# An attention stage: the maxima's three parts made by VectorE one head sooner, their rows sent behind the exponentials, the condition column read in place

## Chip, cores, metric

One core of one Trainium2 chip. The metric is the device time of one execution in microseconds (us), lower is better.

## What is computed

A batch of 8 sequences of 512 rows with 256 columns goes through two halves. The first adds to x an attention over a conditioned x:

```python
dg, db, ug, ub = (conditions @ w for w in (down_gamma, down_beta, up_gamma, up_beta))
w_down = down_project[None] * dg[:, None] + db[:, None]
w_up = up_project[None] * ug[:, None] + ub[:, None]
h = relu(x @ w_down) @ w_up + x                      # per sequence
xn = (h - mean(h)) * rsqrt(var(h) + 1e-5) * gamma + beta
q, k, v = split(xn @ w_qkv.T, 3)                     # 16 heads of 16 columns
sim = where(causal_mask, -big, (q * 16 ** -0.5) @ k.T)
x = x + concat_heads(softmax(sim) @ v)
```

The second half (a low-rank conditioned linear layer and a mixture of 8 experts, two of them chosen per row, beside a shared expert) adds its result to x. The change does not touch it.

## The kernel before

The attention stage (`attention`) is written as a queue by hand for each engine, with semaphores between them. All five queues walk over `STEPS`: step s is one head (128 heads, 16 to a sequence). Four heads are a group (`GH = 4`).

For head s TensorE makes the scores by query row (`scores(s)`, three banks `s_b`), and VectorE takes the negated maximum of each row (`maxima(s)`, four reductions). `LAG = 8` steps later TensorE makes the same scores by key (`scores_by_key(s - 8)`, three banks `t_b`), with the maxima subtracted inside the matmul: three extra rows of `qs` hold the maxima of the group, split in three bf16 parts, against three rows of ones in `ks`. ScalarE takes the exponentials (`exponentials`), GpSimd clears what lies in the future (`clear_future`). When a group of four is complete (`weighed(s)`, every fourth step, s divisible by 4) TensorE multiplies with the values (`weigh_group`), into the bank `ot_b`. One step later ScalarE copies `ot_b` to `ot` (the value copy), TensorE transposes it back into `ot_b` (`fold_group`), VectorE divides by the sums (`normalise`), and GpSimd adds to x (`add_heads`).

The maxima get into `qs` like this: `shift_turn` (TensorE transposes the group's 16 columns of maxima into the projection bank `proj_b`), `shift_split` of VectorE (first part, remainder), `shift_split` of GpSimd (second and third part, `shift_done`), `shift_rows` of ScalarE (three small transfers of 4 KB to rows of `qs`, `shift_in`). `shift_of(s)` says in which step: before, the group of heads 4q to 4q + 3 is turned in step 4q + 5, and ScalarE sends the rows at the head of its step 4q + 6, ahead of its exponentials. The rows are needed by `scores_by_key` in TensorE's step 4q + 8.

Between these the projections of the next sequence are spread over the 16 steps (`PROJECT`, `at_step`). Modulo 16 they stand in: QK0 step 1, QK1 2, MD 3 (weights of the down projection from the condition), MU 4, DN 5, UP0 6, UP1 7, QK2 8, V0 9, V1 10, QK3 11, LN and XH 12, XT0 13, XT1 15. All of them and `shift_turn` share the one bank `proj_b`: each waits for `proj_free` of the one before, which ScalarE or VectorE sends when it has read the bank. Of a QK projection ScalarE makes the first bf16 part, VectorE the remainder, GpSimd the other two parts (L393, L397). TensorE's order within a step is: scores, scores by key, fold, projections, turn, weighing. The matmuls MD (L523) and MU (L526) read the condition of the sequence from a column `cond_cur` that GpSimd copies (L434) in its own step 3, behind what its queue holds from the steps ahead.

SyncE moves the parts of a half sequence out and back in as `qs` and `ks` (1.5 MB a half), loads the transposed x for the next DN, fills a buffer in DRAM, and in the last sequence loads `w_dec` for the second half (L337).

Of the kernel before, what the change touches and what calls it, by code (L numbers as in the profile page):

```python
# [15 lines left out]
P = 128  # L16
# [113 lines left out]
def attention(nc, ctx, k, x, x_t, cond_t, mod_w, down, up, gamma, beta, wqkv_t, w_dec):  # L130
# [3 lines left out]
    GH = 4  # L134
# [28 lines left out]
    causal = sb("causal", [P, P], BF16)  # L163
    cond_cur = sb("cond_cur", [P, 1])
    modw = sb("modw", [P, NMOD])
# [9 lines left out]
    def carve(words):  # L175
# [38 lines left out]
        sem(n) for n in ("made", "ident_ready", "mask_ready", "spare_made"))  # L214
    cond_in, cond_ready, mod_mul, wmod_ready = (
        sem(n) for n in ("cond_in", "cond_ready", "mod_mul", "wmod_ready"))
    proj_full, proj_free = sem("proj_full"), sem("proj_free")
# [22 lines left out]
    def shift_of(s):  # L240

        q, left = divmod(s - GH - 1, GH)
        return q if left == 0 and 0 <= q < HEADS // GH else None
# [21 lines left out]
    with nc.Block() as block:  # L265
# [76 lines left out]
        def _(pool):  # L342
# [20 lines left out]
                   channel_multiplier=1).then_inc(spare_made, 1)  # L363
            pool.wait_ge(cond_in, 16)
            pool.wait_ge(consts_in, 4 * 16)
# [33 lines left out]

            def shift_split(q):  # L400

                pool.wait_ge(proj_free, proj(q, "SH") + 1)
                g.tensor_copy(shift_p[:, q % 2, 1, :], shift_r[:, q % 2, :]).then_inc(shift_second, 1)  # L403
                pool.wait_ge(shift_second, q + 1)
                g.tensor_tensor(shift_p[:, q % 2, 2, :], shift_r[:, q % 2, :], shift_p[:, q % 2, 1, :], ALU.subtract
                                ).then_inc(shift_done, 1)

            def clear_future(g):
# [19 lines left out]
            for s in STEPS:  # L428
                for n, name in at_step[s]:
                    if name == "MD":  # L430

                        if n > 0:
                            pool.wait_ge(proj_full, proj(n - 1, "MU") + 1)
                        g.tensor_copy(cond_cur[:], condt[:, n:n + 1]).then_inc(cond_ready, 1)  # L434
                    project(n, name)
                if shift_of(s) is not None:
                    shift_split(shift_of(s))
                if 0 <= s - LAG < HEADS:
                    clear_future(s - LAG)
                if weighed(s - 1) is not None:  # L440
                    add_heads(weighed(s - 1))


        @block.tensor
        def _(pe):
# [68 lines left out]
            def project(n, name):  # L514
# [6 lines left out]
                if name == "MD":  # L521
                    pe.wait_ge(cond_ready, n + 1)
                    last = nc.tensor.matmul(proj_b[:, 0:2 * HID], cond_cur[:].broadcast_to([P, P]),  # L523
                                            modw[:, 0:2 * HID], start=True, stop=True)
                elif name == "MU":
                    last = nc.tensor.matmul(proj_b[:, 0:2 * D], cond_cur[:].broadcast_to([P, P]),  # L526
                                            modw[:, 2 * HID:NMOD], start=True, stop=True)
# [34 lines left out]
            for s in STEPS:  # L562
                if 0 <= s < HEADS:
                    scores(s)
                if 0 <= s - LAG < HEADS:
                    scores_by_key(s - LAG)
                if weighed(s - 1) is not None:
                    fold_group(weighed(s - 1))
                for n, name in at_step[s]:
                    project(n, name)  # L570
                if shift_of(s) is not None:
                    shift_turn(shift_of(s))
                if weighed(s) is not None:
                    weigh_group(weighed(s))
# [3 lines left out]
        def _(act):  # L578
# [51 lines left out]

            for s in STEPS:
                if weighed(s - 1) is not None:

                    act.wait_ge(pv_done, weighed(s - 1) + 1)
                    nc.scalar.activation(ot[:], ot_b[:], ACT.Copy).then_inc(ot_ready, 1)  # L635
                if s > STEPS[0] and shift_of(s - 1) is not None:
                    shift_rows(shift_of(s - 1))
                if 0 <= s - LAG < HEADS:
                    exponentials(s - LAG)
                for n, name in at_step[s]:  # L640
                    project(n, name)
# [3 lines left out]
        def _(dve):  # L645
# [17 lines left out]
            def shift_split(q):  # L663
                dve.wait_ge(proj_full, proj(q, "SH") + 1)

                since(dve, shift_in[q % 2], 16 * SHIFT * (q // 2))
                since(dve, shift_done, q - 1)
                v.tensor_copy(shift_p[:, q % 2, 0, :], proj_b[0:GH * NQ, 0:P]).then_inc(shift_first, 1)
                dve.wait_ge(shift_first, q + 1)
                v.tensor_tensor(shift_r[:, q % 2, :], proj_b[0:GH * NQ, 0:P], shift_p[:, q % 2, 0, :], ALU.subtract  # L670
                                ).then_inc(proj_free, 1)

            def project(n, name):
# [41 lines left out]
            for s in STEPS:  # L715
# [6 lines left out]
                for n in normal:  # L722
                    project(n, "LN")
                if weighed(s - 1) is not None:
                    normalise(weighed(s - 1))
                for n, name in at_step[s]:
# [922 lines left out]
```

## Time and profile before

| | us |
|---|---|
| median of 3 runs (lowest, highest) | 1068.68 (1065.85, 1074.32) |
| profiled execution | 1075.73 |
| its span, first to last instruction | 1074.0 |
| TensorE matmuls busy | 785.8 (73%) |
| VectorE | 533.2 (50%) |
| GpSimd | 424.0 (39%) |
| ScalarE | 421.1 (39%) |

The span is the profiled execution from its first to its last instruction. The attention stage takes some 690 us of it. Busy times are of that one execution; the issue of transfers and waiting are not busy. Waits are put down to the engine that released them last; "issue" as a releaser says that the profile shows none, which includes time in which the engine's sequencer issues a transfer or waits ahead of one. L numbers are lines of the kernel before. Q behind an engine's name (ACTq, SPq) is its sequencer. In a view of stretches the brackets hold instructions, PEclk is the clock granted to TensorE as a share of 2.4 GHz, and DMA the mean busy share of the transfer engines.

### The profile page before, as it was taken

What the parts mean: (1) busy time and instruction counts of PE and PEld (TensorE: products, weight loads), DVE (VectorE), ACT (ScalarE), POOL (GpSimd) and SP (SyncE); (2) the same over time, 40 slices, a digit from 0 to 9 for tenths busy, and PEclk for the clock granted to TensorE, in tenths of its full rate; (3) what the DMA queues carried; (4) which work ended last, traced back from release to release, by engine and by line L of the source; (5) the groups of instructions that cost most, each with busy time, mean ns of one, the idle gap of its engine ahead of it and who ended that gap; (6) DMA issues with size and microseconds to landing.
All of it is one profiled execution on the core that took longest, in us unless ns stands there. A gap on an engine that the chain in (4) does not pass through costs nothing. (4 is left out here: it accounts for less than half of the span.)

```text
span 1074.0 us, 15057 instructions
## 1 busy us (share of the span) xinstructions
PE 785.8 (73%) x4892; PEld 479.4 (45%) x4892; DVE 533.2 (50%) x1198; ACT 421.1 (39%) x934; POOL 424.0 (39%) x679
## 2 busy tenths in 40 slices
PE   2466877887869779779778677787878359999940
PEld 0223433443434434334334333353467348888830
DVE  5214554554545545535553553156467226666645
ACT  1111242434443343434433345263466136666620
POOL 1213234433343343343343223264477724444420
PEclk9666898988988979889889788896979759999975
DMA  6046342443334154153424700251200013333359
GB/s 222 28 80 143 55 83 71 75 75 80 75 60 109 46 113 71 45 109 60 82 63 80 205 4 2 63 172 46 90 23 24 25 48 89 94 90 92 92 170 339
DMA packets 82357, 93.79 MB, mean 87 GB/s; under 512 B 39087, under 2 KB 71000, under 8 KB 79082
## 3 DMA queue, kind: packets, MB, share of 16 engines
q1 hardware_dynamic: 69482, 76.69, 30.8%
q0 software_dynamic: 5504, 11.54, 3.0%
q10 hardware_dynamic: 7296, 4.59, 1.3%
q8 instruction: 43, 0.70, 0.3%
q14 instruction: 32, 0.26, 0.1%
HBM read 61.73 MB, written 30.67 MB: 86 GB/s over the span
## 5 line engine op out<-in xcount | busy, mean ns | idle before, releaser
L659 DVE TENSOR_REDUCE nmax<-s_b 128x1 f32<-128x512 f32 (+3 forms) x512 | 213.8, 478 | 151.9 <-PE s_b L464 151.9
L587 ACT ACTIVATE probs_t<-t_b 128x512 f32<-128x512 f32 (+1 forms) x384 | 172.7, 537 | 188.8 <-issue 127.8
L1377 PE MATMUL ebank<-ew_hi,split 128*128 (+1 forms) x624 | 151.8, 306 | 12.2 <-DVE x L1551 6.4
L477 PE MATMUL t_b<-qs,ks 99*128 99x512 bf16 (+3 forms) x512 | 109.0, 326 | 46.7 <-ACT probs_t L587 32.6
L460 PE MATMUL s_b<-ks,qs 96*128 96x512 bf16 (+3 forms) x512 | 127.9, 324 | 6.2 <-DVE nmax L659 5.9
L1377 PEld LDWEIGHTS ebank<-ew_hi,split 128*128 128x128 f32 (+1 forms) x624 | 108.7, 193 | 29.6 <-issue 19.6
L501 PE MATMUL ot_b<-probs_t,vh 128*32 128x512 f32 (+3 forms) x1024 | 100.5, 543 | 27.8 <-POOL probs_t L418 23.4
L1354 POOL DMA_INDIRECT yr_d<-arena x72 | 69.0, 959 | 98.5 <-DVE arena L1581 96.4
L415 POOL TENSOR_SCALAR_AFFINE_SELECT probs_t<-probs_t 128x384 f32<-128x384 f32 x128 | 66.3, 518 | 88.8 <-ACT probs_t L587 88.8
L464 PE MATMUL s_b<-causal,ident_b 128*128 128x128 bf16 x512 | 100.3, 232 | 0.0
L393 POOL TENSOR_TENSOR arena<-arena,zeros 128x512 bf16<-128x512 f32 x32 | 33.2, 1038 | 161.7 <-DVE arena L699 161.7
L1377 PE MATMUL ebank<-ew,split 128*128 (+1 forms) x312 | 89.0, 285 | 0.0
L477 PEld LDWEIGHTS t_b<-qs,ks 99*128 99x128 bf16 x512 | 46.2, 103 | 94.8 <-ACT probs_t L587 59.2
L501 PEld LDWEIGHTS ot_b<-probs_t,vh 128*32 128x32 f32 x1024 | 36.5, 129 | 100.4 <-issue 78.6
L460 PEld LDWEIGHTS s_b<-ks,qs 96*128 96x128 bf16 x512 | 53.2, 104 | 61.4 <-issue 24.7
L1347 POOL DMA_INDIRECT disp_d<-zr,slot_i x64 | 66.9, 1045 | 19.4 <-issue 19.4
L551 PE MATMUL proj_b<-arena,wqkv 128*128 128x512 f32 x128 | 68.3, 659 | 5.9 <-ACT vh L619 2.1
L699 DVE SCALAR_TENSOR_TENSOR arena<-proj_b,arena 128x512 f32<-128x512 f32 x32 | 22.1, 692 | 94.6 <-ACT arena L611 94.6
L1581 DVE TENSOR_SCALAR arena<-ebank,arena 128x256 f32<-128x256 f32 x72 | 34.9, 484 | 53.4 <-PE ebank L1377 53.4
L1377 PEld LDWEIGHTS ebank<-ew,split 128*128 128x128 f32 (+1 forms) x312 | 60.7, 195 | 0.3
L635 ACT ACTIVATE ot<-ot_b 128x512 f32<-128x512 f32 x32 | 19.1, 597 | 102.0 <-PE ot_b L501 102.0
L403 POOL CAST shift_p<-shift_r 16x128 bf16<-16x128 f32 x32 | 8.9, 279 | 126.4 <-DVE shift_r L670 126.4
(191 smaller groups left out, 1332.3 us busy)
## 6 DMA issues: line engine op xcount, KB each, us to landing
stack_d<-arena SPq DMA_DIRECT2D x16, 768.0 KB, 4.2
qs<-stack_d SPq DMA_DIRECT2D x96, 128.0 KB, 4.4
arena<-yr_d SPq DMA_DIRECT2D x16, 512.0 KB, 10.2
arena<-in_w_dram SPq DMA_DIRECT2D x9, 704.0 KB, 4.3
ks<-stack_d SPq DMA_DIRECT2D x16, 384.0 KB, 7.8
arena<-disp_d SPq DMA_DIRECT2D x36, 128.0 KB, 2.6
arena<-in_x_t_dram SPq DMA_DIRECT2D x8, 512.0 KB, 5.5
ks<-stack_d SPq DMA_DIRECT2D x16, 256.0 KB, 8.7
```

The source lines that it names most:

```text
L415: g_.affine_select(out=first, in_=first, compare_op=ALU.is_ge, fill=0.0, base=0, pattern=[[0, 3], [1, P]], channel_multiplier=-1).then_inc ...
L460: nc.tensor.matmul(s_b[u][:, at:at + (qt + 1) * P], qs[0:KROWS, ring(g), g % HALF, qt * P:(qt + 1) * P], ks[0:KROWS, ring(g), g % HALF, 0: ...
L464: last = nc.tensor.matmul(s_b[u][:, at + qt * P:at + (qt + 1) * P], ident_b[:], causal[:], start=False, stop=True)
L477: last = nc.tensor.matmul(t_b[u][:, at:at + S - kt * P], ks[:, ring(g), g % HALF, kt * P:(kt + 1) * P], qs[:, ring(g), g % HALF, kt * P:S] ...
L501: last = nc.tensor.matmul(ot_b[j * COL:(j + 1) * COL, kt * P:S], vh[b % 2][:, kt, gp * GH + j, :], probs_t[:, group % 2, j, first:first + ...
L551: last = nc.tensor.matmul(proj_b[:], wqkv[:, kd, at:at + P], xnt[:, kd, :], start=kd == 0, stop=kd == KD - 1)
L587: nc.scalar.activation(probs_t[:, group % 2, g % GH, u * S:u * S + m], t_b[u][:, 0:m], ACT.Exp).then_inc(exp_done, 1)
L659: v.tensor_reduce(nmax[:, g // GH % 2, g % GH * NQ + qt:g % GH * NQ + qt + 1], s_b[u][:, at:at + (qt + 1) * P], AX_X, ALU.max, negate=True ...
L1347: g.indirect_dma_start(out=k.disp_d[:, :], out_offset=bass.IndirectOffsetOnAxis(ap=slot_i[:, t, j:j + 1], axis=0), in_=zr[:, t, j, :], in_ ...
L1354: g.indirect_dma_start(out=k.yr_d[:, :], out_offset=bass.IndirectOffsetOnAxis(ap=index, axis=0), in_=y[:, q % YRING, :], in_offset=None).t ...
L1377: last = nc.tensor.matmul(y_b(n), h(c, m), w[0:m, bass.ds(e, 1), c, :].rearrange("p a n -> p (a n)"), start=c == 0 and i == 0, stop=c == F ...
L1581: v.tensor_scalar(y[:, q % YRING, :], y_b(NT + q), rows[:, q % RROWS, 0, ZW - 1:ZW], None, ALU.mult).then_inc(ey_ready, 1)
```

## The change

`shift_of` makes a group's turn one step earlier, in step 4q + 4. VectorE makes all three parts, GpSimd none. In ScalarE's queue the exponentials come first in a step, then the value copy, then the rows of the group turned one step before. TensorE folds behind the projections and the turn instead of ahead of them; `normalise` and `add_heads` come one step later. MD and MU read the column from the loaded conditions, and the copy with its semaphores is gone.

```diff
     def shift_of(s):
-        q, left = divmod(s - GH - 1, GH)
+        q, left = divmod(s - GH, GH)
         return q if left == 0 and 0 <= q < HEADS // GH else None
...
         @block.gpsimd
-            pool.wait_ge(cond_in, 16)
             pool.wait_ge(consts_in, 4 * 16)
...
-            def shift_split(q):
-
-                pool.wait_ge(proj_free, proj(q, "SH") + 1)
-                g.tensor_copy(shift_p[:, q % 2, 1, :], shift_r[:, q % 2, :]).then_inc(shift_second, 1)
-                pool.wait_ge(shift_second, q + 1)
-                g.tensor_tensor(shift_p[:, q % 2, 2, :], shift_r[:, q % 2, :], shift_p[:, q % 2, 1, :], ALU.subtract
-                                ).then_inc(shift_done, 1)
...
             for s in STEPS:
                 for n, name in at_step[s]:
-                    if name == "MD":
-
-                        if n > 0:
-                            pool.wait_ge(proj_full, proj(n - 1, "MU") + 1)
-                        g.tensor_copy(cond_cur[:], condt[:, n:n + 1]).then_inc(cond_ready, 1)
                     project(n, name)
-                if shift_of(s) is not None:
-                    shift_split(shift_of(s))
                 if 0 <= s - LAG < HEADS:
                     clear_future(s - LAG)
-                if weighed(s - 1) is not None:
-                    add_heads(weighed(s - 1))
+                if weighed(s - 2) is not None:
+                    add_heads(weighed(s - 2))
...
         @block.tensor
                 if name == "MD":
-                    pe.wait_ge(cond_ready, n + 1)
-                    last = nc.tensor.matmul(proj_b[:, 0:2 * HID], cond_cur[:].broadcast_to([P, P]),
+                    pe.wait_ge(cond_in, 16)
+                    last = nc.tensor.matmul(proj_b[:, 0:2 * HID], condt[:, n:n + 1].broadcast_to([P, P]),
                                             modw[:, 0:2 * HID], start=True, stop=True)
                 elif name == "MU":
-                    last = nc.tensor.matmul(proj_b[:, 0:2 * D], cond_cur[:].broadcast_to([P, P]),
+                    last = nc.tensor.matmul(proj_b[:, 0:2 * D], condt[:, n:n + 1].broadcast_to([P, P]),
                                             modw[:, 2 * HID:NMOD], start=True, stop=True)
...
-                if weighed(s - 1) is not None:
-                    fold_group(weighed(s - 1))
                 for n, name in at_step[s]:
                     project(n, name)
                 if shift_of(s) is not None:
                     shift_turn(shift_of(s))
+                if weighed(s - 1) is not None:
+                    fold_group(weighed(s - 1))
                 if weighed(s) is not None:
                     weigh_group(weighed(s))
...
         @block.scalar
             for s in STEPS:
+                if 0 <= s - LAG < HEADS:
+                    exponentials(s - LAG)
                 if weighed(s - 1) is not None:
                     act.wait_ge(pv_done, weighed(s - 1) + 1)
                     nc.scalar.activation(ot[:], ot_b[:], ACT.Copy).then_inc(ot_ready, 1)
-                if s > STEPS[0] and shift_of(s - 1) is not None:
+                if shift_of(s - 1) is not None:
                     shift_rows(shift_of(s - 1))
-                if 0 <= s - LAG < HEADS:
-                    exponentials(s - LAG)
                 for n, name in at_step[s]:
                     project(n, name)
...
         @block.vector
             def shift_split(q):
...
-                since(dve, shift_done, q - 1)
                 v.tensor_copy(shift_p[:, q % 2, 0, :], proj_b[0:GH * NQ, 0:P]).then_inc(shift_first, 1)
                 dve.wait_ge(shift_first, q + 1)
                 v.tensor_tensor(shift_r[:, q % 2, :], proj_b[0:GH * NQ, 0:P], shift_p[:, q % 2, 0, :], ALU.subtract
                                 ).then_inc(proj_free, 1)
+                dve.wait_ge(proj_free, proj(q, "SH") + 1)
+                v.tensor_copy(shift_p[:, q % 2, 1, :], shift_r[:, q % 2, :]).then_inc(shift_second, 1)
+                dve.wait_ge(shift_second, q + 1)
+                v.tensor_tensor(shift_p[:, q % 2, 2, :], shift_r[:, q % 2, :], shift_p[:, q % 2, 1, :], ALU.subtract
+                                ).then_inc(shift_done, 1)
...
-                if weighed(s - 1) is not None:
-                    normalise(weighed(s - 1))
+                if weighed(s - 2) is not None:
+                    normalise(weighed(s - 2))
```

## Rows read from the trace of the kernel before

**Rows 1.** Four stretches: us; busy PE, PEld, DVE, ACT, POOL; PEclk; DMA; GB/s

```profile
306.94:330.86 23.92, 16.98 (x103) 8.02 (x99) 9.12 (x22) 7.90 (x17) 11.08 (x20) 0.79 0.47 105
330.86:347.21 16.35, 14.96 (x106) 7.43 (x103) 11.17 (x27) 7.13 (x15) 4.42 (x10) 1.00 0.34 58
347.21:367.67 20.46, 16.06 (x110) 9.08 (x107) 10.24 (x29) 7.62 (x16) 9.90 (x19) 0.92 0.31 73
367.67:382.03 14.36, 11.75 (x99) 6.27 (x95) 7.70 (x20) 7.26 (x15) 4.42 (x11) 0.88 0.38 56
```

**Rows 2.** TensorE's waits from 306.9 to 382.0 us: total us, times, longest

```profile
PE proj_b L523 <- POOL cond_cur L434: 4.2, 1, 4.2
PE ot_b L501 <- POOL probs_t L418: 3.4, 1, 3.4
PE t_b L477 <- ACT probs_t L587: 3.2, 3, 1.4
PE proj_b L486 <- DVE arena L699: 1.4, 1, 1.4
PE proj_b L486 <- ACT arena L605: 0.9, 1, 0.9
PE proj_b L486 <- ACT vh L619: 0.7, 1, 0.7
```

**Rows 3.** ScalarE's waits over the attention stage

```profile
ACT probs_t L587 <- issue: 127.8, 31, 5.7
```

**Rows 4.** Timeline, steps 2 and 3: start us, us, what [idle before <-releaser]

```profile
315.07 1.79 ACTq L628 DMA_DIRECT2D qs<-shift_p  x3
...
316.91 1.36 ACT L587 ACTIVATE probs_t<-t_b 128x512 f32<-128x512 f32 x3 [5.67 <-issue]
...
322.83 0.55 PE L523 MATMUL proj_b<-modw,cond_cur 128*128 128x128 f32 x1 [4.22 <-POOL cond_cur L434]
```

**Rows 5.** Timeline of step 1

```profile
307.43 1.68 DVE L659 TENSOR_REDUCE nmax<-s_b 128x1 f32<-128x512 f32 x4 [3.65 <-PE s_b L464]
...
308.15 1.36 ACT L587 ACTIVATE probs_t<-t_b 128x512 f32<-128x512 f32 x3 [0.47 <-PE t_b L477]
...
308.28 0.60 PE L511 MATMUL ot_b<-ident,ot 128*128 128x128 f32 x4
...
308.72 1.88 PE L551 MATMUL proj_b<-arena,wqkv 128*128 128x512 f32 x4
...
310.64 0.60 ACT L611 ACTIVATE arena<-proj_b 128x512 bf16<-128x512 f32 x1 [1.12 <-PE proj_b L551]
311.27 0.69 DVE L699 SCALAR_TENSOR_TENSOR arena<-proj_b,arena 128x512 f32<-128x512 f32 x1 [1.54 <-ACT arena L611]
...
312.04 1.04 POOL L393 TENSOR_TENSOR arena<-arena,zeros 128x512 bf16<-128x512 f32 x1 [6.46 <-DVE arena L699]
...
312.44 0.28 DVE L668 CAST shift_p<-proj_b 16x128 bf16<-16x128 f32 x1 [0.48 <-PE proj_b L486]
```

**Rows 6.** Four more stretches: step 4, the weighings of steps 8, 12, 16

```profile
323.20:327.80 4.60, 4.60 (x17) 2.08 (x16) 1.73 (x4) 1.64 (x4) 1.62 (x4) 0.50 1.01 287
344.92:347.21 2.29, 2.29 (x33) 0.94 (x33) 0.78 (x2) 0.60 (x1) 0.78 (x1) 1.00 1.17 154
363.89:367.67 3.78, 3.78 (x32) 1.34 (x33) 1.56 (x4) 0.00 (x0) 1.80 (x3) 0.60 0.63 211
378.94:382.03 3.09, 3.09 (x34) 1.00 (x33) 0.00 (x0) 0.88 (x3) 0.77 (x2) 0.73 1.03 127
```

**Rows 7.** Timeline around the weight load of the last sequence

```profile
601.41 0.42 SPq L337 DMA_DIRECT2D arena<-in_w_dec_dram  x1
...
619.89 1.25 PE L477 MATMUL t_b<-qs,ks 99*128 99x512 bf16 x4 [8.00 <-DMA qs<-shift_p]
```

**Rows 8.** Transfers by issue in the attention stage: count, KB each, us to landing

```profile
arena<-in_x_t_dram SPq DMA_DIRECT2D x6, 512.0 KB, 5.5
...
qs<-shift_p ACTq DMA_DIRECT2D x96, 4.0 KB, 1.7
```

More of the change, by code:

```diff
@@ L163, in attention @@
     causal = sb("causal", [P, P], BF16)
-    cond_cur = sb("cond_cur", [P, 1])
     modw = sb("modw", [P, NMOD])
@@ L214, in attention @@
         sem(n) for n in ("made", "ident_ready", "mask_ready", "spare_made"))
-    cond_in, cond_ready, mod_mul, wmod_ready = (
-        sem(n) for n in ("cond_in", "cond_ready", "mod_mul", "wmod_ready"))
+    cond_in, mod_mul, wmod_ready = (sem(n) for n in ("cond_in", "mod_mul", "wmod_ready"))
     proj_full, proj_free = sem("proj_full"), sem("proj_free")
```

## The prediction, made before the changed kernel ran

> **What bounds it now.** I read the profile by stages first. The change touches the attention stage only, and in it the sum of TensorE's time and its waits is the stage. In one execution that stage repeats a pattern of sixteen heads, and the steady pattern takes 75.09 us (23.92 + 16.35 + 20.46 + 14.36) [rows 1]. The numbers after the length of a stretch there are busy time: TensorE works 59.7 us of it, VectorE 38.2, ScalarE 29.9, GpSimd 29.8. So no engine is full. The question is what TensorE waits for, and that is the second view, its waits within the same 75 us [rows 2]: 4.2 us for the condition column that GpSimd copies, 3.4 us ahead of one weighing for GpSimd, 3.2 us for ScalarE's exponentials to free a score bank, and four waits of 1.4, 0.9, 0.7 and 0.7 us ahead of the small matmul that turns the maxima (the two of 0.7 have one row). Over the whole stage ScalarE stands 127.8 us in 31 places with an inferred releaser of "issue" [rows 3]. The third view, the timeline, says what that is: at 315.07 ScalarE issues the three row transfers, 1.79 us, and only then, at 316.91, do exponentials start, 5.67 us after its last work [rows 4]. It had to wait for `shift_done`, and GpSimd makes the two last parts behind the 2.2 us of the query/key split. The copy of the condition column sits in the same queue, behind the next split and clear, and TensorE's MD matmul, which needs it, goes at 322.83 after 4.22 us idle [rows 4]. The clock that was granted then stands at 0.50 over 323.20 to 327.80 [rows 6].
>
> I count dates from the first score matmul of a step 1, at 306.94. S is a step's scores, K its scores by key.
>
> **What is removed, added, moved.** Durations: S and K together 1.34 (308.28 less 306.94), fold 0.44, a query/key projection about 1.75 on TensorE with its result 1.92 after its start (308.72 to 310.64), three exponentials 1.36, beginning 1.21 after S, ScalarE's first part of a projection 0.60 (the value copy has the same form, and I take the same), VectorE's remainder 0.69, four maxima 1.68 beginning 0.5 after S, one short shift operation 0.28, a GpSimd split 1.04 and about as much again [rows 5].
>
> *The parts.* GpSimd loses two short operations per group; VectorE gains two. The trace has neither on VectorE from on-chip memory to on-chip memory. The nearest row is its own cast, 0.28, and from below nothing; I take 0.28 each, so 1.3 us for the four with gaps. They stand right behind the turn, while TensorE weighs for 2.29 us at the least [rows 6], so I charge nothing. Without that cover (groups 0 and 1, and any whose VectorE is late) it would be 0.6 us each.
>
> *Steps 1 to 4, 23.92 before.* Exponentials 1.2 to 2.6, then the value copy to 3.2. Ahead of them it lay in time in which ScalarE had nothing to read yet. The fold waits for it, but TensorE has QK0 from 1.3 to 3.1 in between, so the wait is 0.2, and it ends at 3.7. ScalarE then issues the rows (3.2 to 5.0), and **behind them** stands QK0's first part: 5.1 to 5.7, VectorE's remainder to 6.4. That is what is late next: QK1 needs the one projection bank, free at 6.5, so TensorE is idle 1.4. QK1 ends at 8.2, its remainder at 9.8. MD, with no copy to wait for, goes at 9.9 where it was at 15.9 (322.83). S4 waits for VectorE's maxima of step 3, begun at 9.8 behind QK1's remainder, until 1.1 of their 1.68 are done, 10.9; K to 12.2, MU to 13.1, its copy to 14.1, the turn 14.4. The weighing has another gate, GpSimd's queue: QK0 split 6.5 to 8.8, clear to 9.5, QK1 split 9.9 to 12.1, clear and add to 13.6, MD to 14.5, clear to 15.3. Weighing at 15.4. For its length the rows give 2.29 at full clock and 3.09 at 0.73 [rows 6]; after this broken-up step I take 3.1. Step 5 begins at 18.5: 5.4 us gained.
>
> *Steps 5 to 8, 16.35 before.* Step 5 loses its turn and the wait (gain 1.1), step 7 the wait for the late exponentials (0.9). Step 6 waits for ScalarE's Relu behind the three issues (loss 0.6). Step 8 now turns between QK2 and the weighing: 1.6 us until QK2 has left the bank, plus 0.33 (loss 1.9). Net a loss of 0.5.
>
> *Steps 9 to 12, 20.46 before.* Gains 0.9 (step 9) and 1.0 (step 11), loss 0.7 (V1 behind the issues), 0.1 for step 12: GpSimd's 3.4 us stays, since QK3's split stays; the turn hides in it. Gain 1.4.
>
> *Steps 13 to 16, 14.36 before.* XT0 is four short transposes and does not cover the value copy: the fold waits 1.4, as much as the turn and its wait give back. Step 15 loses most of its bank wait (gain 1.1), step 16 0.3. The weighing there stays at its 3.09, behind four transposes and a bank wait as before [rows 6]. Gain 1.4.
>
> Per steady pattern 5.4 - 0.5 + 1.4 + 1.4 = 7.7 us, so 67.4 instead of 75.1.
>
> *The stage.* Five steady patterns: 38.5. In the one before, the input of DN bounds it: its 512 KB land 5.5 us after an issue [rows 8] that follows QK1's split, which is not moved, and without weighings ScalarE waits for VectorE's four parts; I count 4.5. In the one after them no MD is left, but three score steps stop waiting: 5. In the last, the rows of one group land late, behind the weight load issued at 601.41, and TensorE stands 8.00 us for them at 619.89 [rows 7]. This is fixed by that load, so what is gained ahead of it in its group is waited away: 1. Sum 49. The profiled execution took 1075.7 us (span 1074.0), so 1026.7; it stands 7.0 above the median of the runs, so against these 1068.7 - 49 = 1019.7, **1020 us**. The column read in place by the matmuls costs nothing: same shape, same broadcast. Its bounds: nothing, and the removed 4.2 us.
>
> The row transfers leave at 3.2 instead of 8.1 (315.07), which puts them behind the loads of a half that SyncE began two steps before. They are needed at K of step 4, 11.6; at the usual 1.7 us [rows 8], or 5 us late, they are hidden. From the other side, where they would land only with those loads as at the weight load [rows 7], it would be 2 to 3 us at step 4.
>
> One rule of the Trainium skill, beside this. It says, in "DMA: Bandwidth & Descriptors", section on issuing engines not being separate DMA queues, that the time a sequencer takes to start a DMA is usually small relative to the DMA itself. This trace disagrees: three issues hold ScalarE 1.79 us while the 4 KB they carry need 1.7 [rows 4, 8]. By the rule the sum would be about 1007 us (rival "more", below); by the row it is 1020, and I keep the row.
>
> **Rivals.**
> *The clock is not won (gain about 26, 1043 us).* The new idle places (1.4 at step 2, 2 at step 4, 1.6 at step 8) come in pieces; for the forecast speaks that waits of 0.7 left the clock at 1.00 over all of steps 5 to 8 [rows 1]; for the rival, that after the 3.4 us ahead of step 12's weighing it was 0.60 [rows 6], and mine lie between. If step 4 stays at 0.50 its 4.60 us would not halve (2.3 lost), its weighing goes to the 3.8 of step 12's (0.7) and step 8's from 2.3 to 3.8 (1.5): gain 3.2 per pattern, 16 for five, and 10 of the other 10.5.
>
> *Nothing is gained (1060 to 1079).* The condition copy was not what set the end but GpSimd's queue behind it, so the weighing of step 4 comes as late as ever. It speaks for it that my step 4 is already gated by GpSimd; against it that GpSimd is busy only 29.8 us in 75, and that although QK0's split begins at 6.5 instead of 5.1 (312.04 [rows 5]), the place in its queue where the column's copy stood (just ahead of 15.9) comes at 12.9.
>
> *Slower (1094 us).* One mechanism: projections no longer cover the value copy now behind the exponentials, and what sits behind the three issues waits in full. Four folds at 1.5 and four copies at 1.8 are 13.2, turns 2.8: 16.0 against the 11.1 that vanish (4.2 + 3.2 + 3.7), 4.9 slower in five patterns, 25. It decides where a projection after K is shorter than 1.9 us; only XT0 is.
>
> *More (below 1007).* The issues hold ScalarE shortly only: without the 1.7 us ahead of each first part, steps 2, 6 and 10 give some 2.5 us per pattern more, 12.5 in five: 1007 us. The rows speak against it (1.79 us in front of every such start). This is what the page's rule above would make of it.
>
> **How the numbers follow.** Chances: forecast 0.62 with its own range 1005 to 1035, clock not won 0.20, nothing 0.07, slower 0.05, more 0.06. Range 1003 to 1043. A measurement of this kernel can tell about 1% from no change. Faster by over 1% is below 1058: 0.62 + 0.20 + 0.06 = 0.88; within it 0.07; slower 0.05.
>
> **What would show it.** TensorE's wait at MD for GpSimd is gone, and less than 0.5 us stands there. The bank wait of 3.2 per pattern falls under 1. ScalarE's "issue" idle of 127.8 falls to some 60, all of it the issues themselves. QK1 waits about 1.4 for VectorE's remainder; the turn waits at steps 4 and 8 only; the fold waits 1.4 after XT0; the 3.4 for GpSimd before step 12's weighing and the wait for the rows behind the weight load stay. The pattern shows about 67 us and a mean clock above 0.90. The forecast is wrong if a weighing waits for the row transfers, if the clock is at 0.50 over step 4, or if VectorE's parts hold up the maxima of the next step.

## The result and the profile after

| | before | changed |
|---|---|---|
| median (lowest, highest), us | 1071.5 (1065.85, 1075.35), 4 runs | 1002.12 (1000.29, 1002.62), 4 runs |
| ratio to before, 95% interval | | 0.9353 (0.9303 to 0.9403) |
| span of the profiled execution | 1074.0 | 1000.3 |

The change makes the kernel 6.5% faster, 69 us, where 49 were forecast; 1002.1 lies just below the range that began at 1003. The direction and most of the mechanisms were right. One mechanism was wrong, and the gain was sized too small. Medians and ratios count fast runs alone; the one slow run, 983.9 us of copy_first below, is left out, and with it that median would be the 975 from which the expectation of three_edits starts.

The page of the changed kernel, three of its rows (in part 5: count | busy us, mean ns | idle before, releaser). Line numbers are those of the changed kernel:

```profile
PE 752.6 (75%) x4892; PEld 482.1 (48%) x4892; DVE 558.0 (56%) x1262; ACT 422.1 (42%) x934; POOL 403.1 (40%) x607
...
L569 ACT ACTIVATE probs_t<-t_b 128x512 f32<-128x512 f32 (+1 forms) x384 | 174.1, 527 | 227.4 <-PE t_b L459 227.3
...
L459 PE MATMUL t_b<-qs,ks 99*128 99x512 bf16 (+3 forms) x512 | 94.0, 305 | 9.1 <-DMA qs<-shift_p 7.6
```

The last of these rows read, in the kernel before:

```profile
L477 PE MATMUL t_b<-qs,ks 99*128 99x512 bf16 (+3 forms) x512 | 109.0, 326 | 46.7 <-ACT probs_t L587 32.6
```

TensorE's matmuls are shorter by 33 us though there are as many (785.8 before), and the mean granted clock of the profiled execution rose from 0.857 to 0.880. ScalarE's exponentials now wait only for TensorE; the 127.8 us of "issue" ahead of them [rows 3] are gone, and of such idle time 7.1 us are left ahead of other work (4.8 in three places ahead of V0's copy, 2.3 in six ahead of XT0's). TensorE stands 9.1 us ahead of the scores by key in place of 46.7, 7.6 of it the one wait for the rows behind the weight load.

The same pattern of sixteen heads, in the four stretches of [rows 1]:

```profile
279.98:295.98 16.00, 13.86 (x99) 7.14 (x99) 9.95 (x24) 7.79 (x17) 10.25 (x17) 1.00 0.67 141
295.98:312.10 16.12, 14.65 (x107) 8.00 (x104) 12.44 (x29) 7.13 (x15) 5.39 (x10) 1.00 0.60 101
312.10:330.40 18.30, 15.35 (x108) 9.43 (x107) 10.74 (x31) 7.73 (x16) 7.70 (x15) 0.92 0.25 66
330.40:341.92 11.52, 10.09 (x98) 6.46 (x95) 8.30 (x22) 7.38 (x15) 3.86 (x9) 0.98 0.36 58
```

It takes 61.94 us where it took 75.09 and where 67.4 were forecast. The waits of TensorE within it, against [rows 2]:

```profile
PE ot_b L483 <- POOL probs_t L407: 2.9, 1, 2.9
PE proj_b L468 <- DVE arena L685: 1.4, 1, 1.4
PE ot_b L493 <- ACT ot L619: 1.2, 1, 1.2
PE ot_b L483 <- issue: 0.9, 1, 0.9
PE proj_b L468 <- ACT arena L581: 0.8, 1, 0.8
```

The column's 4.2 and the exponentials' 3.2 are gone, the four turn waits (3.7) became two (2.2), the fold waits 1.2 at one place, and 2.9 stay for GpSimd. All this the forecast had. It also had three more waits, behind the issues of the rows, and they are missing. This is step 1, start and length in us:

```profile
281.19 0.60 ACT L569 ACTIVATE probs_t<-t_b 128x512 f32<-128x512 f32 x1 [2.49 <-PE t_b L459]
...
281.32 1.88 PE L533 MATMUL proj_b<-arena,wqkv 128*128 128x512 f32 x4
281.53 0.51 ACTq L610 DMA_DIRECT2D qs<-shift_p  x1
281.68 0.59 ACT L569 ACTIVATE probs_t<-t_b 128x512 f32<-128x512 f32 x1
...
282.07 0.61 ACTq L610 DMA_DIRECT2D qs<-shift_p  x1
282.16 0.39 ACT L569 ACTIVATE probs_t<-t_b 128x256 f32<-128x256 f32 x1
...
282.43 0.62 ACT L619 ACTIVATE ot<-ot_b 128x512 f32<-128x512 f32 x1
282.71 0.61 ACTq L610 DMA_DIRECT2D qs<-shift_p  x1
...
283.42 0.60 ACT L593 ACTIVATE arena<-proj_b 128x512 bf16<-128x512 f32 x1 [0.38 <-PE proj_b L533]
...
284.05 0.69 DVE L685 SCALAR_TENSOR_TENSOR arena<-proj_b,arena 128x512 f32<-128x512 f32 x1 [1.90 <-ACT arena L593]
...
284.92 0.59 PE L533 MATMUL proj_b<-arena,wqkv 128*128 128x512 f32 x1
```

The sequencer issues the rows at 281.53, 282.07 and 282.71, **while** the engine works off exponentials and value copy. The last issue ends at 283.32, and QK0's first part starts at 283.42, 2.10 us after its matmuls began, where [rows 5] had 1.92. So the issues hold it back by some 0.2 us, not by their 1.79. The forecast had that first part at 5.1 in the pattern, and it came at 3.4. So QK1 starts at 284.92, 1.6 us before the 6.5 of the forecast, with no bank wait.

Steps 3 and 4 in the timeline, then the stretches (busy PE, PEld, DVE, ACT, POOL; PEclk; DMA; GB/s) of step 4 and the weighings of steps 4 and 16:

```profile
288.21 0.30 PEld L505 LDWEIGHTS proj_b<-modw,condt 128*128 128x128 f32 x2 [0.30 <-DVE arena L685]
...
292.37 0.11 PEld L468 LDWEIGHTS proj_b<-ident,nmax 128*16 128x16 f32 x2 [1.64 <-ACT arena L581]
```

```profile
288.80:292.37 3.57, 2.53 (x14) 1.11 (x14) 2.54 (x7) 2.43 (x7) 3.46 (x6) 1.00 0.25 86
293.69:295.98 2.29, 2.29 (x32) 1.10 (x33) 0.74 (x1) 0.00 (x0) 2.04 (x4) 1.00 0.99 302
339.60:341.90 2.30, 2.30 (x34) 1.41 (x26) 1.71 (x7) 1.04 (x3) 0.86 (x2) 1.00 1.02 132
```

MD goes at 8.2 in the pattern, against 15.9 before and 9.9 forecast. Step 4 runs at full clock where it ran at 0.50, and both weighings take 2.3 us, where 3.1 were assumed.

Over five patterns, the first scores of step 17 to those of step 97 took 376.2 us (156.8 to 533.0), and take 313.6 (154.0 to 467.6).

### The profile page after: what moved, and what is told of

It reads as the page before. It is cut to its first block and busy times, and to the rows that moved or that the text cites. A ratio compares the mean times of both kernels' runs of the same rounds, so it can differ in the third digit from the quotient of the medians.

```text
span 1000.3 us, 15049 instructions
## 1 busy us (share of the span) xinstructions
PE 752.6 (75%) x4892; PEld 482.1 (48%) x4892; DVE 558.0 (56%) x1262; ACT 422.1 (42%) x934; POOL 403.1 (40%) x607
## 5 line engine op out<-in xcount | busy, mean ns | idle before, releaser
L442 PE MATMUL s_b<-ks,qs 96*128 96x512 bf16 (+3 forms) x512 | 124.5, 313 | 7.9 <-DVE nmax L641 4.4
L483 PE MATMUL ot_b<-probs_t,vh 128*32 128x512 f32 (+3 forms) x1024 | 96.1, 517 | 28.9 <-POOL probs_t L407 20.1
L459 PE MATMUL t_b<-qs,ks 99*128 99x512 bf16 (+3 forms) x512 | 94.0, 305 | 9.1 <-DMA qs<-shift_p 7.6
L446 PE MATMUL s_b<-causal,ident_b 128*128 128x128 bf16 x512 | 96.2, 225 | 0.0
L483 PEld LDWEIGHTS ot_b<-probs_t,vh 128*32 128x32 f32 x1024 | 48.0, 125 | 71.9 <-issue 59.4
L1494 ACT ACTIVATE split<-ebank 128x384 fp32r<-128x384 f32 x72 | 35.4, 492 | 56.0 <-PE ebank L1427 56.0
L446 PEld LDWEIGHTS s_b<-causal,ident_b 128*128 128x128 bf16 x512 | 51.9, 101 | 6.6 <-issue 5.0
## 6 DMA issues: line engine op xcount, KB each, us to landing
arena<-yr_d SPq DMA_DIRECT2D x16, 512.0 KB, 10.2
```

Source lines behind the costliest of these rows:

```text
L442: nc.tensor.matmul(s_b[u][:, at:at + (qt + 1) * P], qs[0:KROWS, ring(g), g % HALF, qt * P:(qt + 1) * P], ks[0:KROWS, ring(g), g % HALF, 0: ...
L446: last = nc.tensor.matmul(s_b[u][:, at + qt * P:at + (qt + 1) * P], ident_b[:], causal[:], start=False, stop=True)
L459: last = nc.tensor.matmul(t_b[u][:, at:at + S - kt * P], ks[:, ring(g), g % HALF, kt * P:(kt + 1) * P], qs[:, ring(g), g % HALF, kt * P:S] ...
L483: last = nc.tensor.matmul(ot_b[j * COL:(j + 1) * COL, kt * P:S], vh[b % 2][:, kt, gp * GH + j, :], probs_t[:, group % 2, j, first:first + ...
L1494: nc.scalar.activation(hid_hi[:, q % 2, :], ht_b, ACT.Copy).then_inc(ht_hi, 1)
```

## Experiments

Each ran beside the kernel before, and the ratio is to that kernel, whose median was between 1071.5 and 1076.4 us. So two of these medians that lie less than some 5 us apart are not told apart. Where the text says how much a stretch of the stage gained, that is read from the starts of the scores in one profiled execution of each.

| kernel | median us | ratio (95%) |
|---|---|---|
| changed kernel | 1002.1 | 0.935 (0.930 to 0.940) |
| rows_last | 1000.0 | 0.930 (0.924 to 0.935) |
| six_issues | 1043.2 | 0.975 (0.970 to 0.979) |
| cond_back | 1031.3 | 0.960 (0.955 to 0.965) |
| copy_first | 971.7 | 0.904 (0.900 to 0.907) |
| cond_alone | 1060.6 | 0.988 (0.982 to 0.995) |
| parts_alone | 1064.7 | 0.990 (0.987 to 0.993) |
| pool_parts | 1003.3 | 0.932 (0.925 to 0.940) |
| turn_late | 1045.9 | 0.975 (0.968 to 0.982) |
| sooner_alone | 998.6 | 0.926 (0.922 to 0.931) |
| clear_first | 968.9 | 0.900 (0.895 to 0.905) |
| three_edits | 950.0 | 0.881 (0.876 to 0.886) |
| four_edits | 939.4 | 0.872 (0.867 to 0.877) |

Theory F is the forecast's: an issue holds ScalarE as a whole. Theory H: it holds the sequencer only, and the engine goes on with what it was handed before.

### What the issues of the rows cost

```diff
+                for n, name in at_step[s]:
+                    project(n, name)
                 if shift_of(s - 1) is not None:
                     shift_rows(shift_of(s - 1))
-                for n, name in at_step[s]:
-                    project(n, name)
```

> The changed kernel with one swap: in ScalarE's queue the three row transfers stand behind the projection's first part, not ahead of it. Theory F (that of the forecast: an issue holds all of ScalarE for its 1.79 us, so the first parts of QK0, DN and V0 come 1.7 us late in the changed kernel): the swap frees them, QK1, UP0 and V1 start sooner, some 2.5 us per pattern of 16 heads, 12 to 16 us in all, about 988 us. Theory H (the sequencer issues while the engine works off the exponentials and the value copy it was already handed, and the three issues end at 283.32 just before QK0's result is there at 283.42): nothing to gain, 1002 within 3 us.

Measured 1000.0 (991.7 to 1004.8), not told from the changed kernel. F's 988 lies below its fastest run, and H's forecast holds. The trace says it more sharply. The first part comes 0.2 us sooner, 1.92 us after QK0's matmuls began at 280.57, and all three issues run beside it or behind it:

```profile
282.49 0.60 ACT L593 ACTIVATE arena<-proj_b 128x512 bf16<-128x512 f32 x1 [0.20 <-PE proj_b L533]
282.49 1.79 ACTq L610 DMA_DIRECT2D qs<-shift_p  x3
```

F wanted steps 2, 6 and 10 shorter by 1.4, 0.6 and 0.7 us. In all five steady patterns steps 2 and 6 have the same length in both kernels, 3.05 and 2.49 within 0.01. Step 10 takes 3.06 here and 3.06, 3.06, 3.16, 3.63 and 3.83 in the changed kernel: there the issues sometimes took longer than usual (up to 1.59 us for one) and held V0's copy. Ahead of the first part the issues cost at most some 3 us in five patterns (313.6 against 310.5), and not 12 to 16.

```diff
                 for a in range(SHIFT):
                     act.dma_start(qs[KROWS + a:KROWS + a + 1, ring(g), g % HALF:g % HALF + GH, :],
                                   shift_p[:, q % 2, a, :]).then_inc(shift_in[q % 2], 16)
+                for a in range(SHIFT):
+                    act.dma_start(spill[a:a + 1, q % 2],
+                                  shift_p[:, q % 2, a, :]).then_inc(shift_in[q % 2], 16)
```

> The changed kernel with three more transfers of the same rows to a spare tile behind the three, so 3.6 instead of 1.8 us of issuing per group. Theory F: another 1.8 us of ScalarE per group in front of the first part or the next exponentials, as much again as the first three cost: about 1.7 us at steps 2, 6 and 10, some 4 to 5 us per pattern, 1030 us. Theory H: the first three are covered by 1.9 us of queued work, the next three by nothing, so the first parts come about 1.7 us late too, but here for the first time: QK1, UP0 and V1 wait as the forecast had it (1.4, 0.6, 0.7, so 2.5 to 3 us per pattern), 1017 to 1022 us. In the timeline H has issues beside running exponentials and an idle engine only behind the fourth.

The kernel's waits for the rows count the six in place of the three. Measured 1043.2, 41 us above the changed kernel: more than either theory gave, so the time alone does not speak for H. The timeline of a step 1 does:

```profile
297.48 0.62 ACT L623 ACTIVATE ot<-ot_b 128x512 f32<-128x512 f32 x1
297.77 0.61 ACTq L611 DMA_DIRECT2D qs<-shift_p  x1
...
298.41 1.90 ACTq L614 DMA_DIRECT2D spill<-shift_p  x3
...
300.40 0.60 ACT L594 ACTIVATE arena<-proj_b 128x512 bf16<-128x512 f32 x1 [2.30 <-issue]
...
301.78 0.30 PEld L534 LDWEIGHTS proj_b<-arena,wqkv 128*128 128x128 f32 x2 [1.86 <-DVE arena L689]
```

The first three issues run under the exponentials and the value copy as before. The second three, 1.90 us, end at 300.31, and QK0's first part starts at 300.40, with the engine idle for 2.30 us. QK1 then waits 1.64 us for the bank, the wait that the forecast had put into the changed kernel. From step 2 to step 3 this kernel takes 4.95 us (298.65 to 303.60), the changed one 3.05 (283.59 to 286.64). The size was missed for two reasons that the trace shows but no run separates: V1 waits up to 2.0 us, and the projections that come late bring other steps with them (the pattern takes 68.2 to 72.6 us against 61.9 to 63.8), and the rows that the transfers to the spare tile share a semaphore with come later behind the weight load (10.2 us instead of 7.6).

### The parts of the change, taken back or made alone

`cond_back` is the changed kernel with `cond_cur`, its copy in GpSimd's step 3 and its semaphore put back; `cond_alone` is the kernel before with them taken out.

> The changed kernel with the condition column copied by GpSimd again, in its step 3 behind QK1's split and two clears. From the changed kernel's timeline GpSimd reaches that place at 291.9, where MD now starts at 288.2: 3.9 us more per pattern in six patterns, 23 us, and about 1.5 us each if the clock falls again over step 4: 1025 to 1034 us. A theory in which GpSimd's queue as a whole gates the weighing of step 4 (so the copy is not what counts) has under 5 us, 1002 to 1007.

> The kernel before with the condition column read in place and nothing else changed. The 4.2 us wait of MD for GpSimd goes in six patterns, GpSimd's queue then gates the weighing of step 4 about 3.5 us sooner than before, and the clock may stay up over step 4: 3.5 to 5.5 us per pattern, so 1040 to 1052 us against 1073. If only the queue's place behind the copy mattered and the next wait takes it all: over 1065.

In the changed kernel the copy costs 29 us (1031.3, where 1025 to 1034 were expected). TensorE's wait for it is back, total, times and longest in us:

```profile
PE proj_b L513 <- POOL cond_cur L426: 23.5, 6, 4.1
```

It is 3.9 a time, and the step that follows takes 9.7 us at a clock of 0.52 instead of 7.2 at 1.00. Alone on the kernel before the column gave 14 us, less than expected: step 3 there still waits for the exponentials (1.2 us), which ScalarE begins only after the rows, and then for QK1's remainder behind them (0.9), and step 4 stays slow, 7.4 us at 0.61. The times alone, 14 against 29, overstate the difference. Over the five steady patterns, where the column acts, it is worth 17.9 us on the kernel before (376.2 to 358.3) and 27.7 in the changed one (313.6 against 341.3), half as much again. Much of the rest arises behind step 113, where no column is read any more: cond_alone takes 7.4 us longer there than the kernel before (478.0 against 470.6). No run here shows why.

`copy_first` swaps two blocks of ScalarE's queue in the changed kernel, so that the value copy stands where it was before the change:

```diff
+                if weighed(s - 1) is not None:
+
+                    act.wait_ge(pv_done, weighed(s - 1) + 1)
+                    nc.scalar.activation(ot[:], ot_b[:], ACT.Copy).then_inc(ot_ready, 1)
                 if 0 <= s - LAG < HEADS:
                     exponentials(s - LAG)
-                if weighed(s - 1) is not None:
-
-                    act.wait_ge(pv_done, weighed(s - 1) + 1)
-                    nc.scalar.activation(ot[:], ot_b[:], ACT.Copy).then_inc(ot_ready, 1)
```

> The changed kernel with the value copy ahead of the exponentials again, where the kernel before has it; all else as changed. If moving it back was a loss (the weighing is done 0.3 us after the scores begin, the exponentials need 1.2, so the copy is free ahead of them, while behind them the fold waits 20.7 us in 15 places): 984 to 992 us. If it was needed (copy first delays the exponentials): no faster than 1002.

Measured 971.7, some 30 us faster than the changed kernel, more than expected. Moving the copy back is the one part of the change that a run shows to cost time. Over the attention stage TensorE waits in the changed kernel:

```profile
PE ot_b L493 <- ACT ot L619: 20.7, 15, 1.6
PE ot_b L483 <- POOL probs_t L407: 20.1, 7, 2.9
...
PE t_b L459 <- DMA qs<-shift_p: 7.6, 1, 7.6
```

and in copy_first the first of these is nearly gone:

```profile
PE ot_b L493 <- ACT ot L617: 0.7, 1, 0.7
```

`pool_parts` is the changed kernel with GpSimd making the second and third part again, in its step 4q + 4; `parts_alone` is the kernel before with VectorE making them in its step 4q + 5.

> The changed kernel with the second and third part made by GpSimd again, in the same early step (4q + 4), rows sent behind the exponentials. If the place one head sooner is what counts and not who makes the parts: GpSimd has them at about 295.7 in its queue, and ScalarE issues the rows at 297.4 at the earliest, so 1000 to 1008 us. If moving them off GpSimd is what counts: 1015 or more.

> The kernel before with all three parts of the maxima made by VectorE, in the step where it had them (one head later than the changed kernel), and sent ahead of ScalarE's exponentials as before. The rows leave ScalarE about 1.1 us sooner behind a QK split (313.9 instead of 315.07), but VectorE's next maxima start 1 us later: 1064 to 1078 us, no clear change. If GpSimd's share was the reason of the 5.7 us in which ScalarE stood, more than 1 us per group is gained, below 1050.

Who makes the parts makes no difference that these runs can tell once they are made early: 1003.3 against 1002.1. In the late step it is worth 1%: TensorE's wait for the exponentials falls from 32.6 us in the same view of the kernel before to 11.0, and the one for VectorE's maxima rises from 5.9 to 13.0:

```profile
PE s_b L450 <- DVE nmax L649: 13.0, 25, 1.5
PE t_b L467 <- ACT probs_t L577: 11.0, 23, 0.6
```

ScalarE stands still at the place where it stood before, since its sequencer waits there for the last part:

```profile
ACT probs_t L577 <- issue: 112.6, 29, 5.1
```

`turn_late` has the changed kernel's `shift_of` put back to 4q + 5, `sooner_alone` is the kernel before with nothing but this line:

```diff
-        q, left = divmod(s - GH - 1, GH)
+        q, left = divmod(s - GH, GH)
```

> The changed kernel with the turn in step 4q + 5, as before; everything else as changed. The turn again waits for QK0, DN, V0 and XT0 to leave the bank, the fold stands behind it, and VectorE's four parts (1.3 us and gaps) are no longer under the weighing but ahead of the next maxima: 3 to 6 us per pattern, 1022 to 1045 us. If the place of the turn does not matter: 1002 within 5.

> The kernel before with one line changed: the turn in step 4q + 4 instead of 4q + 5. GpSimd still makes two parts, the rows stand ahead of the exponentials, the fold ahead of the projections, the column is copied. Theory H: what held ScalarE was waiting for the last part, not the issuing; with the parts made under the weighing the rows go out while the value copy runs, and the bank wait (32.6 us) and most turn waits go. The column's copy stays (cond_back: 29 us), but the value copy does not wait (copy_first: 27 us the other way), so 1000 to 1020 us: this line alone gives most of the change. Theory F: rows ahead of the exponentials hold them 1.8 us per group and the bank wait stays in part, 1035 to 1055.

With the late turn the rest of the change is worth 2.5% (1.9 to 3.2; 1045.9 us, just above what was expected), the early turn alone 7.4%, as much as the whole change or slightly more (998.6 against 1002.1, ratios 0.926 and 0.935). In turn_late the turn waits for the banks again, and the rows, which now leave ScalarE behind the exponentials of one step later, come too late in seven places:

```profile
PE t_b L459 <- DMA qs<-shift_p: 21.3, 7, 9.3
...
PE proj_b L468 <- ACT arena L587: 11.0, 6, 1.8
```

In sooner_alone TensorE's wait for the exponentials is nearly gone, though the rows still stand ahead of them in ScalarE's queue. The column, GpSimd, the rows behind the weight load and the turn (9.9 us in seven places) are what is left of size:

```profile
PE proj_b L523 <- POOL cond_cur L434: 21.4, 6, 3.6
PE ot_b L501 <- POOL probs_t L418: 20.1, 7, 2.9
PE t_b L477 <- DMA qs<-shift_p: 12.0, 2, 9.7
...
PE t_b L477 <- ACT probs_t L587: 3.8, 7, 1.2
```

ScalarE's "issue" ahead of them falls from 127.8 us in 31 places to 13.6 in five:

```profile
ACT ot L635 <- PE ot_b L501: 107.8, 31, 6.8
ACT probs_t L587 <- PE t_b L477: 92.8, 87, 10.4
...
ACT probs_t L587 <- issue: 13.6, 5, 5.7
```

A step 1 shows where the issues went; its scores begin at 280.88:

```profile
281.02 0.60 ACT L635 ACTIVATE ot<-ot_b 128x512 f32<-128x512 f32 x1 [1.43 <-PE ot_b L501]
281.03 1.79 ACTq L628 DMA_DIRECT2D qs<-shift_p  x3
...
282.87 1.36 ACT L587 ACTIVATE probs_t<-t_b 128x512 f32<-128x512 f32 x3 [1.25 <-PE t_b L477]
```

The last part is long made, so the sequencer issues right behind the value copy, and the engine makes the copy meanwhile. The copy and the time until the scores by key are there (1.21 us after the scores begin, so 282.09) cover 1.0 of the 1.79 us. The exponentials start 0.05 us behind the last issue, 0.8 us late, which TensorE hardly feels (3.8 us in seven places). In the step of [rows 4] they could by the same count have started at 313.55 and started at 316.91, 3.4 us late: 1.5 of that was the wait for the last part, until 315.07, and 1.8 was the issuing. The early turn takes away the first and covers most of the second. So H is right that queued work covers the issues, and F that what stands behind them in the queue waits until they end.

That the whole change is no faster than this one line fits two of its other parts cancelling, the column (29 us) against the value copy (some 30 us), each measured in the changed kernel. No run takes both back together, so this is not shown. The fold's new place behind the projections and the later `normalise` and `add_heads` have no run of their own either.

### Where the rest of the time is

`clear_first` changes GpSimd's order within a step of the changed kernel:

```diff
+                late = [(n, name) for n, name in at_step[s] if name[:2] == "QK"]
                 for n, name in at_step[s]:
-                    project(n, name)
+                    if (n, name) not in late:
+                        project(n, name)
                 if 0 <= s - LAG < HEADS:
                     clear_future(s - LAG)
+                for n, name in late:
+                    project(n, name)
```

> The changed kernel with one swap in GpSimd's queue: within a step it clears the future of the head before it splits a query or key projection. The 20.1 us in 7 places that the weighing of step 12 waits for GpSimd go, and the full clock comes back there; the turn of that step then waits for QK3's remainder some 0.3 us. 978 to 990 us. If the queue behind pays it back (parts out later, the loads of the next half later): 995 or more.

Measured 968.9, 33 us faster, where 12 to 24 were expected. The 20.1 us in front of step 12's weighing are gone, and that step takes 4.1 us in place of 8.6. A part comes back one step later, as XT0's transposes (L531) that wait until VectorE has read the turn from the bank, and the fold's wait falls too:

```profile
PE ot_b L497 <- ACT ot L623: 13.6, 9, 1.6
PE proj_b L531 <- DVE shift_r L655: 10.4, 6, 1.8
```

`three_edits` is copy_first and clear_first together with one more wait in SyncE's queue, which holds the weight load of the last sequence until the rows of an earlier group are there:

```diff
                 if i == B - 1 and h == 2:
+                    sp.wait_ge(shift_in[1], 16 * SHIFT * 14)
```

`four_edits` moves besides the load of the transposed x four steps ahead (`NEXT_ROWS = -30 + 16` for `-26 + 16`).

> The changed kernel with the value copy ahead of the exponentials (copy_first), the clear ahead of the split (clear_first) and the weight load of the last sequence held until the rows of its second group of maxima are there, so that TensorE no longer waits 7.6 us for them. If the three add up: 975 less 15 to 20 less 5 to 8, 947 to 957 us. If they share a wait: 960 to 972.

> three_edits with the transposed x of the next DN loaded four steps sooner, ahead of the parts going out, so that the 5.1 us that DN waits for it in the first pattern go: 3 to 5 us less than three_edits, or nothing where the load then delays the parts of the half.

The first comes as expected, 950.0 us. The second gains 10.7 us where 3 to 5 were expected: 939.4 us, 12.8% below the kernel before and 6.3% below the changed one. In the traces the first pattern gives 5.6 of the 10.5 us between the two profiled executions; 4.5 arise behind the last scores, where the moved load does nothing, and no run says why. What TensorE still waits for in the last:

```profile
PE proj_b L532 <- DVE shift_r L656: 10.4, 6, 1.8
PE proj_b L473 <- DVE arena L690: 9.9, 7, 1.4
```

## Why the prediction was wrong, step by step

*The frame* held: attention stage only, a pattern of 16 heads, TensorE's waits as the currency. The last stretch from step 97 to the end gave 8.3 us (541.0 to 532.7), the forecast had 5 and 1. All of it, 8.6, came before step 113, and nothing behind. Ahead of step 1 the changed kernel lost 1.5 us, which the forecast did not have.

*The column.* MD's wait for GpSimd went as forecast, and cond_back shows it at 3.9 us a time.

*The turn under the weighing.* Right: turn waits only at steps 4 and 8, 0.8 and 1.4 us where 1.0 and 1.6 were forecast, and VectorE's four operations hidden. The last of them takes longer than the 0.28 assumed, a median of 0.49 us and up to 1.15, and nothing waits for it.

*The issues in front of the projections: the step that failed.* "ScalarE then issues the rows (3.2 to 5.0), and behind them stands QK0's first part" is wrong where it lets the issues begin only when the engine's work is done. They lie at 1.6 to 3.3, beside work of the engine, and the first part starts at 3.4 and not at 5.1. It made three terms: QK1's wait of 1.4 at step 2, Relu's 0.6 at step 6, V1's 0.7 at step 10. Measured lengths of these steps are 3.1, 2.5 and 3.1 against 4.5, 3.1 and 3.7 forecast, 2.6 us per pattern and 13 in five. The forecast had read the 1.79 us from a place in which nothing was queued ahead of them, and charged them in full where three exponentials and a copy were. Its rival "more", at 1007 us with a chance of 0.06, had this effect, though not for its reason: the issues are as long as in the forecast (1.79 us from 281.53 to 283.32), but run beside other work. Two of its signs failed with it: QK1 did not wait for VectorE's remainder, and the "issue" idle did not fall to some 60 us but vanished ahead of the exponentials.

The rule it was weighed against, in the Trainium skill's "DMA: Bandwidth & Descriptors", section "Issuing engines are not separate DMA queues", says that the time to start a DMA is usually small relative to the DMA itself. The forecast set three issues, 1.79 us, against the landing of one transfer, 1.7. Transfer by transfer it is a median of 0.61 us for the issue against 1.7 to the landing, about a third. That comparison decides nothing here: in the place where the issues stand they cost some 0.2 us a time, and six_issues shows when they cost more.

*The clock: a term mis-sized.* Both weighings that were given 3.1 us take 2.29 and 2.3, 1.6 us per pattern. Ahead of step 16's the bank wait of 1.4 us is gone, where the forecast left 0.3. For step 4's the reason given was a broken-up step; six_issues does have the wait of 1.6 us at step 2, and its weighing of step 4 still takes 2.29 us at 1.00. So this error is not a consequence of the first. The mean granted clock of the pattern's stretches is 1.00, 1.00, 0.92 and 0.98, after 0.79, 1.00, 0.92 and 0.88.

*Together* per pattern, stretch by stretch: forecast 18.5, 16.9, 19.1, 13.0; measured 16.0, 16.1, 18.3, 11.5. Of the 5.4 us, issues and clock are 4.2; the remaining 1.2 are small terms of the walk, step 15 (2.2 us where 2.9 were forecast) the largest, which no run separates. Five patterns are 62.6 us of gain against 38.5, and that is where the forecast fell short.

*GpSimd at step 12, the value copy at step 13, the rows behind the weight load, x for DN in the first pattern* came about as forecast: 2.9 (the forecast kept 3.4), 1.2 (1.4), 7.6 (8.0), and the first pattern gained 4.2 (4.5). That the value copy's new place was a loss stood in the forecast as terms of 0.2 and 1.4 per pattern, 8 us in five; copy_first gains 10.2 us there. It gains as much again, 10.0 us, from step 97 on, where most folds have no projection to cover the copy (step 101 takes 1.8 us in place of 3.7), and there the forecast named no such term.

*Rivals.* The clock was won at step 4; "nothing" and "slower" did not happen. "More" came nearest, and its 1007 us was still too high, since the clock's part was missing in it too.

## What to carry to other kernels

Before charging an engine for the issue of a transfer, look what it was handed ahead of it. Here 1.8 us of issues cost some 0.2 us beside queued work of that length, 0.8 us beside a copy alone, and their full time, and the wait for what they send as well, where the queue was empty. In a kernel whose engines wait for each other, place an operation by what stands at its date and not by which engine is least busy: here one line that moved a turn under a long matmul group gave 7%, and who made the parts gave 1% or nothing. When several edits go in together, take each back by itself; one of them may hide what another costs.

## What was not expected of the hardware

The issue of three transfers from ScalarE's queue, 0.51 to 0.61 us each, ran beside three exponentials and a copy of the same engine (281.53 to 283.32 against 281.19 to 283.05). What stands behind the issues in the queue still waits for the last of them: it starts 0.05 to 0.1 us after (283.42 here, 300.40 after 300.31 in six_issues, 282.87 after 282.82 in sooner_alone).
